# DLRM tower on one core: an eighth feature looked up on TensorE, its ids in a two-pair ring, and the dense vectors in a tile of their own

## The chip, the core and the metric

The kernel runs on one core of one Trainium2 chip. The metric is the device time of one execution in microseconds (us); less is better. Three runs of the kernel before took 424.98, 426.09 and 429.32 us, median 426.09 us. Engines are named as in the profile: PE (TensorE matmuls), PEld (its weight loads), DVE (VectorE), ACT (ScalarE), POOL (GpSimd), SP (the engine that issues most DMAs); SPq is SP's queue of DMA instructions.

## What is computed

For each of 2048 samples there are one dense vector of 128 numbers and 26 ids. Each id picks a row of 128 numbers from its own table; 12 tables have 1000 rows, the others 1250 to 125000. The dot products of all pairs of these 27 vectors (26 x 25 / 2 pairs of features, and 26 with the dense vector), together with the dense vector twice, go through three dense layers:

```
e = stack([tbl_f[ids[:, f]] for f in range(26)], axis=1)        # 2048 x 26 x 128
sd = einsum('bfd,bd->bf', e, dense)                             # 26 products with the dense vector
pairs = einsum('bfd,bgd->bfg', e, e)[:, upper triangle]         # 325 products
h = concat([dense, sd, pairs, dense], axis=1)                   # 607 columns
h = relu(h @ W_top1 + b_top1); h = relu(h @ W_top2 + b_top2); y = h @ W_top3
```

Everything is 32-bit floating point.

## The kernel before

**Tiling.** The samples go in 8 chunks (`NCHUNK`) of 256 samples (`CHUNK`), each in two halves q = 0, 1 of 128 (`Q`). The 27 vectors of a sample stand in the order `vector_order`: first the gathered features, then the dense vector, then the `SMALL` = 7 features of 1000-row tables that are looked up on TensorE.

**Gathered features.** POOL issues one indirect DMA per feature and half (L258): 19 features x 16 halves = 304. Each brings 128 rows into `rows[q]`. PE turns them by transposes (L633) in groups of up to four vectors, T0 to T4 (`TGROUPS`; the last holds the dense vector too), into a PSUM bank `psT`, and ACT copies them (`copy_transposes`) into `vec[u]`, where the 27 vectors of a sample lie side by side. POOL fetches a half one chunk ahead, as soon as the transposes have read the same place of `rows[q]`.

**Looked-up features.** A small table lies in SBUF as 8 pieces of 125 rows, split into a high part and a low part (`table_hi`, `table_lo`, made at the start by `upper` on ACT and `split` on DVE). The ids of the chunk are broadcast to all partitions (`wanted`, by SP, `load_wanted`). `onehots` on DVE compares them with the row numbers: 8 comparisons per feature in two halves of four (L540). `look_up` on PE then multiplies: 16 matmuls per feature (L614). Two features share a PSUM bank, and ACT copies the pair (`copy_pair`). The ids are loaded in two DMAs per chunk, features 0 to 3 and features 4 to 6, each into its own place, and each for the chunk after the next comparisons: in step m, SP loads the ids of chunk m + 2 as soon as DVE has used those of chunk m + 1.

**Steps.** `step(m)` runs through q = 0, 1 and in each through h = 0 to 3. On PE one h is: a look-up for chunk m + 1, if there is one (`looked_up`; at q = 1, h = 2 there is none, with 7 features), the transposes of the next half (`QUARTERS`; at h = 3 both T3 and T4), at q = 1 one of four parts of the layers of chunk m - 1 (`mlp`), and the products of chunk m (L642, `batch_products`). In the order of the program the look-ups of a step are numbered 0 to 6 here; number 4 opens the second half-step q = 1. Before step 0 comes a start in which the tables are loaded, split and used for chunk 0; the last step (`last_step`) has no look-ups. Step 6 takes another order in its second half (`late`).

**First layer.** Per 128 outputs, `mlp` adds one product with the dense vectors (L668, read out of `vec[u]`, one number in 27) and three with the pairs (L674). A 32-bit matmul is two PE instructions in the profile.

**SP's queue.** SP issues its DMAs in the order of its program and waits in that order. Per step: the dense rows and the index list of a half, the ids of that half (`load_wanted`, after a wait on `onehot_ready`), the same for q = 1, and then `through_dram(m)`: wait until all products of chunk m are copied, four stores to DRAM (L344), wait until they have landed, six loads of the pairs (L364). So `through_dram(m - 1)` runs on SP while PE is in the first part of step m, and what step m asks of SP comes after it.

Of the kernel before, what the change touches and what calls it, by code (L numbers as in the profile page):

```python
# [5 lines left out]
SMALL_ROWS = 1000  # L6
SMALL = 7

# [26 lines left out]
def dlrm_tower(nc: bass.Bass, dense, ids, small_ids, tables, w_pairs, w_top1, b_top1, w_top2, b_top2, w_top3, out):  # L35
# [29 lines left out]
    P = 128  # L65
# [23 lines left out]
    NPAIRS = (SMALL + 1) // 2  # L89
    FIRST_SMALLS = SMALL - SMALL // 2  # L90

# [52 lines left out]
    with ctx:  # L144
        def sb(name, shape, dt=fp32):
            return ctx.enter_context(nc.sbuf_tensor(name, shape, dt))
# [16 lines left out]
        table_lo = sb("table_lo", [KP, SMALL, KS * D], fp32r)  # L163
        wanted = sb("wanted", [P, SMALL, CHUNK], i32)
        row_of = sb("row_of", [P, KS])
# [111 lines left out]
        def _(sp):  # L277
# [7 lines left out]

            def load_wanted(m, i):

                a, b = ((0, FIRST_SMALLS), (FIRST_SMALLS, SMALL))[i]
                part = small_ids[a:b, bass.ds(m * CHUNK, CHUNK)]
                sp.dma_start(wanted[:, a:b, :], part.unsqueeze(0).broadcast_to([P, b - a, CHUNK]))\  # L290
                  .then_inc(wanted_ready[i], 16)

# [17 lines left out]
            def step(m, u, first, last):  # L310
# [6 lines left out]
                for q in range(Q):  # L317
                    if not last:

                        sp.wait_ge(t_full, t_fill(m, q, NT - 1) + 1)  # L320
                        load_dense(m + 1, q)
                    if more:
                        load_index(m + 2, u, q)

                        sp.wait_ge(onehot_ready, 2 * SMALL * (m + 1) + 2 * (FIRST_SMALLS, SMALL)[q])
                        if not isinstance(m, int):

                            sp.sem_inc(wanted_started, 1)
                        load_wanted(m + 2, q)
                for q in range(Q) if last else [None]:  # L330
# [46 lines left out]
            load_dense(0, 1)  # L377
            for i in range(STAGES, SMALL + 2):
                load_table(i)
            for q in range(Q):  # L380
                load_index(1, 1, q)
            for i in range(2):
                sp.wait_ge(onehot_ready, 2 * (FIRST_SMALLS, SMALL)[i])
                load_wanted(1, i)
            over_chunks(sp, step)
# [10 lines left out]
        def places(u, q, v, n):  # L396

            return vec[u][:, q * P * V:(q + 1) * P * V].rearrange("d (b v) -> d v b", v=V)[:, v:v + n, :]

        @block.scalar  # L400
        def _(act):
            def copy(o, i):
                return act.activation(o, i, ACT.Copy)  # L403
# [11 lines left out]
            def copy_transposes(m, u, q, t):  # L415

                act.wait_ge(t_full, t_fill(m, q, t) + 1)
                vs = TGROUPS[t]
                return copy(places(u, q, vs[0], len(vs)),
                            psT[t_fill(standing(m, u), q, t) % 2][:, 0:len(vs) * P].rearrange("d (v b) -> d v b", b=P))  # L420
# [89 lines left out]
        def _(dve):  # L510
# [10 lines left out]
            def onehots(m, i):  # L521

                if i in (0, FIRST_SMALLS):
                    dve.wait_ge(wanted_ready[i // FIRST_SMALLS], 16 * (m + 1))

                used = (2 * SMALL - NPAIRS) * m + 3 * (i // 2)
                for half in range(2):
# [10 lines left out]
                    for k in range(HALF):  # L538
                        o = half * HALF + k
                        last = dve.tensor_scalar(onehot[:, half, k, :], wanted[0:KP, i, :], row_of[0:KP, o:o + 1], None,  # L540
                                                 ALU.is_equal)
# [58 lines left out]
        def _(pe):  # L600
# [45 lines left out]
            def mlp(m, u, h, q=None):  # L646
# [18 lines left out]
                if h < 2:  # L665
                    for j in range(2 * h, 2 * h + 2):
                        to = layer1(m, h)[:, j % 2, samples]
                        pe.matmul(to, w1d[:, j * P:(j + 1) * P],  # L668
                                  vec[u][:, :].rearrange("d (n s v) -> d s n v", s=S, v=V)[:, :, groups, G],
                                  start=True, stop=False)  # L670
# [129 lines left out]
```

## Time and profile before

| what | value |
| --- | --- |
| three runs | 424.98, 426.09, 429.32 us |
| span of the profiled execution, first to last instruction | 422.5 us |
| median of the runs less that span | 3.6 us |
| PE busy, share of the span | 362.7 us, 86% |
| POOL busy | 290.2 us, 69% |
| DVE busy | 234.6 us, 56% |
| ACT busy | 223.8 us, 53% |
| mean DMA rate | 102 GB/s |

The profile is of one execution. Busy time leaves out the issuing of DMAs and register work, so POOL's share understates how long it is taken. Matmuls overlap, so the pace of PE is the distance between starts, not the length of one. In a timeline a row is the start in us, the length, the engine, the line, the instruction, how many, and in brackets the idle time before it and what ended it. A window row gives the busy time of each engine in a stretch, the granted clock of TensorE (1.00 is 2.4 GHz, 0.5 is 1.2 GHz), the DMA share and rate.

### The profile page before, as it was taken

How to read it: one execution, taken by the hardware profiler on the slowest of the kernel's cores; microseconds unless marked ns; L12 is line 12 of the kernel's file. 1: busy time of each engine (PE TensorE's matmuls, PEld its weight loads, DVE VectorE, ACT ScalarE, POOL GpSimd, SP SyncE). 2: the span in 40 equal slices, each digit the busy share in tenths (PEclk: the TensorE clock that was granted, in tenths of full speed). 3: DMA queues.
4: the chain of work that ended last, by engine and by line, in shares of the span. 5: the costliest groups of instructions: out<-in, count | busy, mean ns of one | idle time of the engine just before them, and what ended most of it. 6: DMA issues, size and time to landing. Idle time of an engine off the chain costs nothing.

```text
span 422.5 us, 7767 instructions
## 1 busy us (share of the span) xinstructions
PE 362.7 (86%) x2752; PEld 327.1 (77%) x2752; DVE 234.6 (56%) x634; ACT 223.8 (53%) x354; POOL 290.2 (69%) x312
## 2 busy tenths in 40 slices
PE   0368599997799999999399999998999999897987
PEld 0357498996688988898288988988888988786775
DVE  0669777885255962677126774379445862531401
ACT  1164356874346762677126774567556664565412
POOL 6777777777777777777777777777777777772000
PEclk9979999998999999999699999999999999899999
DMA  5997653554414433444513447245615532343120
GB/s 85 241 248 171 137 121 108 85 127 110 98 50 95 119 105 104 86 109 117 107 51 81 106 115 113 59 94 122 138 52 92 123 96 57 81 128 60 30 40 0
DMA packets 53581, 42.89 MB, mean 102 GB/s; under 512 B 34312, under 2 KB 47207, under 8 KB 53554
## 3 DMA queue, kind: packets, MB, share of 16 engines
q1 hardware_dynamic: 43810, 22.59, 26.9%
q0 software_dynamic: 9728, 19.94, 17.6%
q8 instruction: 16, 0.26, 0.2%
q14 instruction: 11, 0.09, 0.1%
q10 hardware_dynamic: 16, 0.01, 0.0%
HBM read 36.76 MB, written 5.76 MB: 101 GB/s over the span
## 4 chain that ended last, share of the span: by engine, by line
PE 48%; POOL 18%; DMA 9%; issue 9%; ACT 7%; SPq 5%; DVE 2%; POOLq 0%; ACTq 0%
POOL rows L258 18%; PE psT L614 17%; PE psG L642 12%; PE psM L674 6%; ACT vec L403 5%; PE psT L633 4%; PE psM L668 4%; DMA gram<-in_tbl 3%; PE psM L693 3%; DMA rows<-in_tbl,index 2%; DMA products<-gram 2%; SPq L301 2%; DVE onehot L540 1%; SPq L364 1%; SPq L344 1%
## 5 line engine op out<-in xcount | busy, mean ns | idle before, releaser
L258 POOL DMA_INDIRECT rows<-in_tbl,index x304 | 289.1, 951 | 93.4 <-issue 90.5
L403 ACT ACTIVATE vec<-psT 128x256 f32<-128x256 f32 (+2 forms) x144 | 122.1, 972 | 97.0 <-PE psT L614 67.4
L540 DVE TENSOR_SCALAR onehot<-wanted,row_of 125x256 fp32r<-125x256 int32 x448 | 140.2, 382 | 46.0 <-PE psT L614 33.9
L614 PE MATMUL psT<-onehot,table_hi 125*128 125x256 f32 x448 | 118.7, 301 | 27.6 <-DVE table_lo L518 15.7
L614 PE MATMUL psT<-onehot,table_lo 125*128 125x256 f32 x448 | 113.5, 290 | 0.0
L614 PEld LDWEIGHTS psT<-onehot,table_hi 125*128 125x128 f32 x448 | 88.6, 198 | 31.4 <-issue 24.3
L642 PE MATMUL psG<-vec 128*108 128x104 f32 x1024 | 108.9, 260 | 2.7 <-ACT vec L403 1.9
L642 PEld LDWEIGHTS psG<-vec 128*108 128x108 f32 x1024 | 105.2, 177 | 6.1 <-issue 2.2
L512 DVE COPY gram<-psG 32x208 f32<-32x208 f32 (+2 forms) x160 | 73.7, 518 | 38.5 <-PE psG L642 37.1
L614 PEld LDWEIGHTS psT<-onehot,table_lo 125*128 125x128 f32 x448 | 88.9, 199 | 0.0
L403 ACT ACTIVATE gram<-psG 32x208 f32<-32x208 f32 (+2 forms) x160 | 75.6, 552 | 19.3 <-PE psG L642 18.5
L633 PE MATMUL psT<-ident,rows 128*128 128x128 f32 x320 | 51.0, 284 | 24.8 <-DMA rows<-in_tbl,index 13.4
L633 PEld LDWEIGHTS psT<-ident,rows 128*128 128x128 f32 x320 | 37.6, 145 | 29.7 <-issue 16.4
L560 DVE SCALAR_TENSOR_TENSOR hid_lo<-psM,hid_hi 128x512 fp32r<-128x512 f32 x14 | 9.7, 692 | 77.2 <-ACT hid_hi L429 77.2
L674 PEld LDWEIGHTS psM<-pairs,w1p 118*128 118x128 f32 (+1 forms) x168 | 33.6, 200 | 17.5 <-issue 14.0
L674 PE MATMUL psM<-pairs,w1p 118*128 118x256 f32 (+1 forms) x168 | 42.3, 388 | 0.0
L668 PE MATMUL psM<-vec,w1d 128*128 128x256 f32 x56 | 30.7, 638 | 0.3 <-DMA pairs<-products 0.3
L429 ACT ACTIVATE hid_hi<-psM 128x512 fp32r<-128x512 f32 x14 | 8.4, 598 | 41.0 <-PE psM L674 41.0
L403 ACT ACTIVATE table_hi<-gram 125x1024 fp32r<-125x1024 f32 x7 | 7.5, 1068 | 20.5 <-DMA gram<-in_tbl 20.5
L693 PE MATMUL psM<-hid_hi,w_hi 128*128 128x256 f32 x64 | 13.5, 292 | 0.0
L693 PE MATMUL psM<-hid_lo,w_hi 128*128 128x256 f32 x64 | 12.8, 281 | 0.0
L693 PE MATMUL psM<-hid_hi,w_lo 128*128 128x256 f32 x64 | 12.7, 280 | 0.0
(29 smaller groups left out, 100.8 us busy)
## 6 DMA issues: line engine op xcount, KB each, us to landing
products<-gram SPq DMA_DIRECT2D x28, 175.5 KB
rows<-in_tbl,index POOLq DMA_INDIRECT x304, 2.5
wanted<-in_small_ids SPq DMA_DIRECT2D x8, 512.0 KB, 8.7
gram<-in_tbl SPq DMA_DIRECT2D x7, 448.0 KB
wanted<-in_small_ids SPq DMA_DIRECT2D x8, 384.0 KB, 6.7
pairs<-products SPq DMA_DIRECT2D x21, 104.0 KB
rows<-in_r_dense_features SPq DMA_DIRECT2D x16, 64.0 KB, 4.1
gram<-in_W_top SPq DMA_DIRECT2D x4, 256.0 KB
```

The costliest lines, as they stand in the source:

```text
L258: pool.indirect_dma_start(out=rows[q][:, v * D:(v + 1) * D], out_offset=None, in_=tables[GATHERED[v]], in_offset=bass.IndirectOffsetOnAxis ...
L301: sp.dma_start(to[p:p + n, :], table[p:p + n, :]).then_inc(staged_ready[i % STAGES], 16)
L403: return act.activation(o, i, ACT.Copy)
L512: return dve.tensor_copy(o, i)
L540: last = dve.tensor_scalar(onehot[:, half, k, :], wanted[0:KP, i, :], row_of[0:KP, o:o + 1], None, ALU.is_equal)
L560: dve.scalar_tensor_tensor(hid1_lo[:, 2 * h:2 * h + 2, :], layer1(m, h)[:, :, :], 0.0, hid1_hi[:, 2 * h:2 * h + 2, :].bitcast(fp32), ALU.m ...
L614: last = pe.matmul(psT[bank][:, i % 2 * CHUNK:(i % 2 + 1) * CHUNK], part[:, i, o * D:(o + 1) * D], onehot[:, half, k, :], start=o == 0 and ...
L633: last = pe.transpose(psT[bank][:, v % 4 * P:(v % 4 + 1) * P], rows[q][:, v * D:(v + 1) * D], ident[:, :])
L642: last = pe.matmul(psG[h % 2][0:S * V, g // 4, g % 4 * S * W:(g % 4 + 1) * S * W], mine, mine.rearrange("d (s v) -> d s v", v=V)[:, :, 0:W ...
L668: pe.matmul(to, w1d[:, j * P:(j + 1) * P], vec[u][:, :].rearrange("d (n s v) -> d s n v", s=S, v=V)[:, :, groups, G], start=True, stop=False)
L674: last = pe.matmul(to, w1p[0:end, t, j * P:(j + 1) * P], mine[0:end, t, samples], start=False, stop=t == KT - 1)
L693: last = pe.matmul(psM[0][:, j, :], w[:, i, j * P:(j + 1) * P], x[:, i, :], start=i == 0 and w is w2_hi and x is hid1_hi, stop=i == J1 - 1 ...
```

## The change

`SMALL` is 8 in place of 7: one feature fewer is gathered (18, so 288 indirect DMAs), and one more is looked up, so that every h of a step has a look-up, the one at q = 1, h = 2 among them. The last transpose group holds three vectors, two gathered ones and the dense one.

The ids of the looked-up features no longer have a place for every feature. `wanted` is a ring of two pairs: the eight features are four pairs, pair p goes to slot p mod 2. `replace_wanted(m, p)` waits until DVE has compared pair p and then loads pair p + 2 in its slot: pairs 2 and 3 of the same chunk, or pairs 0 and 1 of the next one. In `step(m)`, q = 0 replaces pairs 0 and 1 of chunk m + 1, and q = 1 pairs 2 and 3. In the start two such loads stand between the loads of the tables.

The dense vectors get a tile `dense_t[u]`: ACT copies them once more out of PSUM, with the sample order that the first layer wants, and L668 reads them there without gaps.

```diff
-SMALL = 7
+SMALL = 8
-    FIRST_SMALLS = SMALL - SMALL // 2
+    SLOTS_WANTED = 2
-        wanted = sb("wanted", [P, SMALL, CHUNK], i32)
+        wanted = sb("wanted", [P, 2 * SLOTS_WANTED, CHUNK], i32)
+        dense_t = [sb(f"dense_t{u}", [D, S, GROUPS]) for u in range(2)]
-            def load_wanted(m, i):
-                a, b = ((0, FIRST_SMALLS), (FIRST_SMALLS, SMALL))[i]
-                part = small_ids[a:b, bass.ds(m * CHUNK, CHUNK)]
-                sp.dma_start(wanted[:, a:b, :], part.unsqueeze(0).broadcast_to([P, b - a, CHUNK]))\
-                  .then_inc(wanted_ready[i], 16)
+            def load_wanted(m, pair):
+                slot = pair % SLOTS_WANTED
+                part = small_ids[2 * pair:2 * pair + 2, bass.ds(m * CHUNK, CHUNK)]
+                sp.dma_start(wanted[:, 2 * slot:2 * slot + 2, :], part.unsqueeze(0).broadcast_to([P, 2, CHUNK]))\
+                  .then_inc(wanted_ready[slot], 16)
+            def replace_wanted(m, pair):
+                sp.wait_ge(onehot_ready, 2 * SMALL * m + 4 * (pair + 1))
+                if not isinstance(m, int):
+                    sp.sem_inc(wanted_started, 1)
+                load_wanted(m + (pair + SLOTS_WANTED) // NPAIRS, (pair + SLOTS_WANTED) % NPAIRS)
...
                     if more:
                         load_index(m + 2, u, q)
-                        sp.wait_ge(onehot_ready, 2 * SMALL * (m + 1) + 2 * (FIRST_SMALLS, SMALL)[q])
-                        if not isinstance(m, int):
-                            sp.sem_inc(wanted_started, 1)
-                        load_wanted(m + 2, q)
+                    for pair in (2 * q, 2 * q + 1):
+                        if not last and (more or q == 0):
+                            replace_wanted(m + 1, pair)
                 for q in range(Q) if last else [None]:
                     through_dram(m, u, q)
...
-            for i in range(STAGES, SMALL + 2):
+            for pair in (0, 1):
+                load_table(STAGES + pair)
+                replace_wanted(0, pair)
+            for i in range(STAGES + 2, SMALL + 2):
                 load_table(i)
...
-            for i in range(2):
-                sp.wait_ge(onehot_ready, 2 * (FIRST_SMALLS, SMALL)[i])
-                load_wanted(1, i)
+            for pair in (2, 3):
+                replace_wanted(0, pair)
...
                 act.wait_ge(t_full, t_fill(m, q, t) + 1)
                 vs = TGROUPS[t]
+                if G in vs:
+                    copy(dense_t[u][:, :, q * SUBGROUPS:(q + 1) * SUBGROUPS],
+                         psT[t_fill(standing(m, u), q, t) % 2][:, (len(vs) - 1) * P:len(vs) * P].rearrange("d (n s) -> d s n", s=S))
...
-                if i in (0, FIRST_SMALLS):
-                    dve.wait_ge(wanted_ready[i // FIRST_SMALLS], 16 * (m + 1))
+                slot = i // 2 % SLOTS_WANTED
+                if i % 2 == 0:
+                    dve.wait_ge(wanted_ready[slot], 16 * (NPAIRS // SLOTS_WANTED * m + i // 2 // SLOTS_WANTED + 1))
...
-                                  vec[u][:, :].rearrange("d (n s v) -> d s n v", s=S, v=V)[:, :, groups, G],
+                        pe.matmul(to, w1d[:, j * P:(j + 1) * P], dense_t[u][:, :, groups],
                                   start=True, stop=False)
```

**SP's queue at the border of steps 0 and 1, before.** First the end of `through_dram(0)` (loads of `pairs`), then what step 1 asks for: the dense rows, the index list and four features' ids of chunk 3, then the same for the second half, with three features' ids.

```order
L364 DMA pairs<-products 104x1x256 [waits ones_ready,gram_stored]
L364 DMA pairs<-products 13x256
L364 DMA pairs<-products 104x1x256
L364 DMA pairs<-products 13x256
L364 DMA pairs<-products 104x1x256
L364 DMA pairs<-products 13x256
L284 DMA rows<-in_r_dense_features 128x128 [waits t_full]
L280 DMA index<-in_ids 128x26
L290 DMA wanted<-in_small_ids 128x4x256 [waits onehot_ready]
L284 DMA rows<-in_r_dense_features 128x128 [waits t_full]
L280 DMA index<-in_ids 128x26
L290 DMA wanted<-in_small_ids 128x3x256 [waits onehot_ready]
```

The same place now:

```order
L370 DMA pairs<-products 104x1x256 [waits ones_ready,gram_stored]
L370 DMA pairs<-products 13x256
L370 DMA pairs<-products 104x1x256
L370 DMA pairs<-products 13x256
L370 DMA pairs<-products 104x1x256
L370 DMA pairs<-products 13x256
L285 DMA rows<-in_r_dense_features 128x128 [waits t_full]
L281 DMA index<-in_ids 128x26
L291 DMA wanted<-in_small_ids 128x2x256 [waits onehot_ready] x2
L285 DMA rows<-in_r_dense_features 128x128 [waits t_full]
L281 DMA index<-in_ids 128x26
L291 DMA wanted<-in_small_ids 128x2x256 [waits onehot_ready] x2
```

The first two id loads of step 1 now bring pairs 2 and 3 of chunk 2, the chunk whose ids DVE compares in this very step; before, both loads were for chunk 3. They stand in the same place, behind the pair loads of `through_dram(0)`.

**DVE's queue in step 0, before**, from the comparisons of feature 2 to those of feature 4 of the next chunk, with the copy of a batch of products between them.

```order
L540 TENSOR_SCALAR onehot<-wanted,row_of 125x256 [waits onehot_used]
L540 TENSOR_SCALAR onehot<-wanted,row_of 125x256 x3
L540 TENSOR_SCALAR onehot<-wanted,row_of 125x256 [waits t_full]
L540 TENSOR_SCALAR onehot<-wanted,row_of 125x256 x3
...
L512 COPY gram<-psG 32x8x26 [waits gram_full0]
L512 COPY gram<-psG 64x8x26
L512 COPY gram<-psG 32x8x26 x2
L512 COPY gram<-psG 44x8x26
L540 TENSOR_SCALAR onehot<-wanted,row_of 125x256 [waits onehot_used,wanted_ready1]
```

The same place now:

```order
L552 TENSOR_SCALAR onehot<-wanted,row_of 125x256 [waits onehot_used,wanted_ready1]
L552 TENSOR_SCALAR onehot<-wanted,row_of 125x256 x3
L552 TENSOR_SCALAR onehot<-wanted,row_of 125x256 [waits t_full]
L552 TENSOR_SCALAR onehot<-wanted,row_of 125x256 x3
...
L523 COPY gram<-psG 32x8x26 [waits gram_full0]
L523 COPY gram<-psG 64x8x26
L523 COPY gram<-psG 32x8x26 x2
L523 COPY gram<-psG 44x8x26
L552 TENSOR_SCALAR onehot<-wanted,row_of 125x256 [waits onehot_used,wanted_ready0]
```

Every second feature now waits for ids. Feature 4 waits for the second load into slot 0, the one that SP issues after `through_dram(m - 1)`.

**ACT's queue at the end of a second half-step (q = 1, h = 3), before**: the copy of the last look-up, alone in its bank, then T3 and T4.

```order
L403 ACTIVATE vec<-psT 128x128 [waits t_full]
L403 ACTIVATE vec<-psT 128x128
L403 ACTIVATE vec<-psT 128x4x128 [waits t_full] x2
L440 ACTIVATE hid<-psM 1x4x64 [waits mlp_full]
L444 DMA out<-hid 1x256 [waits mlp_copied]
```

The same place now:

```order
L411 ACTIVATE vec<-psT 128x2x128 [waits t_full]
L411 ACTIVATE vec<-psT 128x2x128
L411 ACTIVATE vec<-psT 128x4x128 [waits t_full]
L411 ACTIVATE dense_t<-psT 128x4x32 [waits t_full]
L411 ACTIVATE vec<-psT 128x3x128
L451 ACTIVATE hid<-psM 1x4x64 [waits mlp_full]
L455 DMA out<-hid 1x256 [waits mlp_copied]
```

The pair's copies are twice as wide, and T4 is copied in two pieces.

## Rows read from the trace of the kernel before

**Rows 1.** The page: busy time, share of the span, count of each engine.
```profile
PE 362.7 (86%) x2752; PEld 327.1 (77%) x2752; DVE 234.6 (56%) x634; ACT 223.8 (53%) x354; POOL 290.2 (69%) x312
```
**Rows 2.** Windows, steps 1, 3, 4, 6 and last: length, busy times (count), PEclk, DMA.
```profile
84.20:135.80 51.60, 45.14 (x340) 40.70 (x341) 28.07 (x79) 26.81 (x43) 39.09 (x42) 0.97 0.41 98
181.00:234.30 53.30, 45.00 (x343) 40.51 (x342) 27.88 (x78) 26.71 (x43) 40.20 (x44) 0.94 0.40 93
234.30:279.45 45.15, 43.55 (x343) 39.17 (x342) 28.04 (x78) 26.73 (x43) 34.18 (x37) 1.00 0.51 100
324.60:369.05 44.45, 41.18 (x316) 37.68 (x314) 25.66 (x70) 26.35 (x44) 33.78 (x36) 0.96 0.34 87
369.05:422.50 53.45, 45.90 (x331) 39.01 (x329) 12.05 (x25) 22.90 (x41) 11.45 (x13) 1.00 0.23 53
```
**Rows 3.** Timeline of PE: transposes that waited for gathered rows.
```profile
102.08 1.11 PE L633 MATMUL psT<-ident,rows 128*128 128x128 f32 x4 [3.12 <-DMA rows<-in_tbl,index]
110.28 0.66 PE L633 MATMUL psT<-ident,rows 128*128 128x128 f32 x4 [2.56 <-DMA rows<-in_tbl,index]
207.43 1.11 PE L633 MATMUL psT<-ident,rows 128*128 128x128 f32 x4 [6.58 <-DMA rows<-in_tbl,index]
```
**Rows 4.** Groups by form: busy us, mean ns | idle before, releasers.
```profile
L258 POOL DMA_INDIRECT rows<-in_tbl,index x304 | 289.1, 951 | 93.4 <-issue 90.5 <-PE psT L633 1.2 <-DMA index<-in_ids 1.0
L403 ACT ACTIVATE vec<-psT 128x256 f32<-128x256 f32 x48 | 28.5, 711 | 53.0 <-PE psT L614 50.8 <-issue 2.2
L403 ACT ACTIVATE vec<-psT 128x128 f32<-128x128 f32 x16 | 5.4, 455 | 16.8 <-PE psT L614 16.7
```
**Rows 5.** Timeline of PE in step 4: look-up 4, then transposes and first layer.
```profile
252.04 0.38 PE L614 MATMUL psT<-onehot,table_hi 125*128 125x256 f32 x1
...
254.03 0.60 PE L633 MATMUL psT<-ident,rows 128*128 128x128 f32 x4
254.47 1.09 PE L668 MATMUL psM<-vec,w1d 128*128 128x256 f32 x2
255.38 1.48 PE L674 MATMUL psM<-pairs,w1p 118*128 118x256 f32 x6
256.69 1.10 PE L668 MATMUL psM<-vec,w1d 128*128 128x256 f32 x2
```
**Rows 6.** Timeline of SP's queue in step 4, which begins at 234.30.
```profile
237.13 4.41 SPq L344 DMA_DIRECT2D products<-gram  x4
245.74 4.09 SPq L364 DMA_DIRECT2D pairs<-products  x6
250.58 0.37 SPq L284 DMA_DIRECT2D rows<-in_r_dense_features  x1
...
252.00 0.38 SPq L290 DMA_DIRECT2D wanted<-in_small_ids  x1
```
**Rows 7.** The page's DMA issues: count, KB each, median us from issue to landing.
```profile
wanted<-in_small_ids SPq DMA_DIRECT2D x8, 512.0 KB, 8.7
wanted<-in_small_ids SPq DMA_DIRECT2D x8, 384.0 KB, 6.7
rows<-in_r_dense_features SPq DMA_DIRECT2D x16, 64.0 KB, 4.1
```
**Rows 8.** Timeline of DVE in step 4: the comparisons for look-up 4.
```profile
249.14 2.54 DVE L540 TENSOR_SCALAR onehot<-wanted,row_of 125x256 fp32r<-125x256 int32 x8
```
**Rows 9.** Window just after PE's idle 6.58 us.
```profile
207.43:211.53 4.10, 4.10 (x12) 3.40 (x13) 0.00 (x0) 1.19 (x1) 3.10 (x4) 0.54 0.27 71
```
**Rows 10.** Timeline of DVE in the start: splits of two tables in succession.
```profile
37.21 1.27 DVE L518 TENSOR_TENSOR table_lo<-gram,table_hi 125x1024 fp32r<-125x1024 f32 x1
...
40.97 1.27 DVE L518 TENSOR_TENSOR table_lo<-gram,table_hi 125x1024 fp32r<-125x1024 f32 x1
```
**Rows 11.** Timeline of PE: a look-up in step 6, the last first layer.
```profile
364.41 0.36 PE L614 MATMUL psT<-onehot,table_hi 125*128 125x256 f32 x1 [1.85 <-DVE onehot L540]
...
410.20 0.71 PE L668 MATMUL psG<-vec,w1d 128*128 128x128 f32 x2 [1.25 <-DMA rows<-products]
```

More of the change, by code:

```diff
@@ L539, in onehots @@
                         o = half * HALF + k
-                        last = dve.tensor_scalar(onehot[:, half, k, :], wanted[0:KP, i, :], row_of[0:KP, o:o + 1], None,
+                        last = dve.tensor_scalar(onehot[:, half, k, :], wanted[0:KP, 2 * slot + i % 2, :], row_of[0:KP, o:o + 1], None,
                                                  ALU.is_equal)
@@ L667, in mlp @@
                         to = layer1(m, h)[:, j % 2, samples]
-                        pe.matmul(to, w1d[:, j * P:(j + 1) * P],
-                                  vec[u][:, :].rearrange("d (n s v) -> d s n v", s=S, v=V)[:, :, groups, G],
+                        pe.matmul(to, w1d[:, j * P:(j + 1) * P], dense_t[u][:, :, groups],
                                   start=True, stop=False)
```

## The prediction

> **What bounds the kernel now.** I read the page first. PE is the busiest engine [rows 1], but neither its 86% nor POOL's 69% says which of them sets the time, so the next view is a window per step. Steps 2, 4 and 5 take 45.15 to 45.2 us each at full clock; one of them stands in [rows 2]. Steps 1 and 3 take 51.60 and 53.30 us at a lower mean clock. The timeline of PE tells why: transposes wait for gathered rows, 3.12, 2.56 and 6.58 us [rows 3], 12.3 us in all, and after each long pause PE is slow for a while. So PE sets the pace, and POOL holds it up now and then.
>
> POOL's own pace comes from the groups by form [rows 4]: 951 ns per indirect DMA and 90.5 us of issuing spread over the 304, 0.30 us each, so 1.25 us apiece and 304 x 1.25 = 381 us. A chunk of 38 takes 47.6 us, longer than PE's 45.15. That is why PE catches up with POOL and must wait.
>
> **The change, part by part.** A step is counted from its first look-up; [rows 2] has the starts.
>
> *POOL.* 16 DMAs fewer, 16 x 1.25 = 20 us. A chunk of 36 takes 45.1 us, so POOL no longer sets the pace of anything that takes longer than that. The waits of [rows 3] go, with the slow stretches behind them: at most 51.60 + 53.30 - 2 x 45.15 = 14.6 us. What is late next decides, and that is the ids, below.
>
> *PE.* One look-up more per step: 252.04 to 254.03, 2.0 us [rows 5]; two transposes fewer, at 0.44 us for four: -0.2. In the first layer two L668 passes take 0.91 us (254.47 to 255.38), while six L674 passes take 1.31 (to 256.69), 0.22 each [rows 5]. Both are 32-bit matmuls over 256 columns; L668 reads one number in 27, L674 reads without gaps. If the new tile lets L668 run as L674 does, each of the four per chunk falls from 0.91 to 0.44: -1.9 us. It could also gain nothing. I take -1.9, since the L674 row is the same work read as the new tile will be read.
>
> *ACT.* At the end of a step the pair copy is 711 ns wide in place of 455, twice [rows 4]: +0.5 us ahead of T4, which wants that bank, so PE waits 0.5 longer. The dense copy, about the 455 ns of the 128x128 form [rows 4], 16 times, lies beside other PE work: after T4 of q = 1 PE still has a part of the layers and a batch of products to do, and after T4 of q = 0 PE waits longer for something else, as follows. If that cover were gone it would cost up to 0.5 us per step.
>
> *DVE.* Eight comparisons more per chunk, 2.5 us [rows 8], in a slot where it had none; DVE is 56% busy [rows 1]. They run beside PE's first layer and products. Nothing.
>
> *The ids.* This is the step on which the forecast rests. Before, both id loads of a step served the next step and had a whole step to land. Now the load for pair 2 (features 4 and 5) is issued and needed in the same step, and it stands in SP's queue behind the previous chunk's trip through DRAM. [rows 6] has that queue in step 4, which begins at 234.30: stores from 237.13, pair loads from 245.74, dense rows at 250.58, ids at 252.00, 17.7 us into the step. There are six such rows, 16.2 to 17.7 us after their steps' starts; I take 17.2. Look-up 4 of the kernel before starts at 252.04 [rows 5], also 17.7 us into the step. So the ids are only asked for when they should have been compared already; DVE was ready at 249.14 [rows 8].
>
> How long they take to land: 512 KB at this place takes 8.7 us, 384 KB in the calmer second half 6.7, and 64 KB of dense rows 4.1 [rows 7]. The dense rows were issued 1.4 us ahead of the ids and land 2.7 us after the ids are issued; the 6.0 us that are left move 512 KB, so 256 KB take 3.0, and pair 2 lands after 5.7. The bounds are 4.1 and 8.7. Then DVE makes the first half of the comparisons, 2.54 / 2 = 1.3 us [rows 8], and PE starts look-up 4 at 17.2 + 5.7 + 1.3 = 24.2 us in place of 17.7: a stall of 6.5 us. The Trainium skill has a fit for one DMA on GpSimd's path, 2.0 us plus the bytes over 436 GB/s (DMA: Bandwidth & Descriptors, section on the anatomy of one DMA); an estimate by it is 2.6 us for 256 KB, a stall of 3.4 us and some 447 us in all. By the same fit 512 KB would take 3.2 us where the trace shows 8.7, so here the trace disagrees.
>
> After a pause as long PE's granted clock is 0.54 over 4.1 us [rows 9], which loses 4.1 x 0.46 = 1.9 us. It may lose less, down to nothing, if what runs then is held by something else; I take 1.9.
>
> From look-up 4 to the end of a step PE now needs 45.15 - 17.7 = 27.4 us; with 2.0 - 0.1 - 1.9 + 0.5 it is 27.9. A new step is 24.2 + 1.9 + 27.9 = 54.0 us. The next step's trip through DRAM starts with that step, so the stall does not shrink from step to step.
>
> *Step 6* has its own order. Its last look-up waited 1.85 us for DVE [rows 11], because the comparisons stood behind a batch copy; now another feature is compared in that place, and I drop the wait and 1.2 us of slow clock: 44.45 + 6.5 + 1.9 + 2.0 - 1.9 - 1.85 - 1.2 = 49.9 us.
>
> *The start.* One table more through the split and the comparisons: 40.97 - 37.21 = 3.8 us [rows 10]. The id loads that now stand between table loads hold tables 6 and 7 back on SP, while the first id loads are smaller and let the first tables land sooner; bounds 0 and 8. *Step 0* has no trip through DRAM ahead of its ids: 2.0 - 0.2 + 0.5 = +2.2 us. *The last step* gains on eight full and half first-layer pairs, but part of that stands ahead of a wait for DRAM of 1.25 us [rows 11]: -1.7.
>
> **The sum.** Steps 2, 4 and 5: 3 x 8.85 = 26.5. Step 1: 54.0 - 51.6 = 2.4. Step 3: 0.7. Step 6: 5.4. Start 3.8, step 0 2.2, last step -1.7. Together +39.3 us on the profiled span of 422.5 us: 461.8. The median of the runs, 426.09, lies 3.6 us above that span, so **465 us**.
>
> **The rivals.**
>
> - *The ids land in time* (the other side, faster). Then POOL's 20 us count: a step is 45.15 + 0.4 and up to 0.2 for the dense copy, 45.7; steps 1 and 3 lose 13.5, steps 2, 4 and 5 gain 1.6, step 6 loses 3.0, and with start, step 0 and last step it is -10.6: 416 us. It decides at one point: the load must be issued by 17.7 - 1.3 - 5.7 = 10.7 us into a step, ahead of the pair loads at 11.4 [rows 6]. For it: POOL does wait for nothing and PE does wait for POOL. Against it: SP issues in order and nothing in the change takes the trip through DRAM out of the way. Chance 0.08.
> - *The ids land sooner than I think.* At 4.1 us, as 64 KB do, the stall is 1.6 shorter: 465 - 6 x 1.6 = 456. Chance 0.13.
> - *They land as late as the big load does*, since pair 3 is issued just behind and shares the way: 3.0 more in six steps, 483 us. For it: step 3's wait of 6.58 [rows 3] fell in a stretch with exactly these loads. Chance 0.12.
> - *The first layer does not get faster*: 1.9 in six steps and 1.7 at the end, 478 us. Chance 0.06.
> - A start that is stretched by the new loads, or something unseen, holds the last 0.03. The forecast has 0.58.
>
> **Range and chances.** 447 to 481 us: below, the shorter landing and less loss by the clock together; above, the slow first layer and most of the late landing. It leaves out the case at 416 and the tail of the late one. A difference under 1%, 4.3 us, is about what three runs that spread from 424.98 to 429.32 us cannot tell from none. Faster by over 1%: 0.07, the first rival with little taken off for a partial stall. Within 1%: 0.03, a stall of some 2 us. Slower by over 1%: 0.90.
>
> **What the profile after would show.** The ids: in steps 1 to 6 DVE idle ahead of its comparisons, ended by the DMA of `wanted`, and PE idle some 6.5 us ahead of the look-up that opens q = 1, ended by DVE; SP's load of pair 2 at 17 us into the step, landing 5.7 later; granted clock near a half behind it. Steps of 54 us. POOL with waits for PE's transposes, no wait of PE for rows. The first layer: L668 two passes in 0.44 us. If look-up 4 starts 17 to 18 us into a step, the forecast is wrong at its root; if it starts near 22 or 27, the landing was mis-sized.

## The result and the profile after

The changed kernel takes **467.75 us** (median of four runs, 466.85 to 468.49), beside 425.59 us for the kernel before (four runs, 424.98 to 429.32): a ratio of 1.096, 95% interval 1.0913 to 1.1008. Forecast were 465 us and a range of 447 to 481. The profiled execution has a span of 466.7 us.

The page after: the span, the busy times that answer to [rows 1], the chain's shares by line, and the id loads that answer to [rows 7].

```profile
span 466.7 us, 8137 instructions
...
PE 375.9 (81%) x2864; PEld 353.4 (76%) x2864; DVE 254.1 (54%) x699; ACT 226.8 (49%) x371; POOL 276.2 (59%) x296
...
PE psT L626 19%; PE psG L654 12%; PE psM L685 7%; DMA wanted<-in_small_ids 7%; DMA products<-gram 7%; SPq L370 5%; SPq L350 4%; DMA gram<-in_tbl 4%; PE psT L645 4%; ACT vec L411 4%; PE psM L704 4%; ACT gram L411 3%; PE psM L680 3%; DVE onehot L552 2%; SPq L310 2%
...
wanted<-in_small_ids SPq DMA_DIRECT2D x32, 256.0 KB, 5.5
```

Every engine's share has gone down, although PE and DVE do more work than before: nobody became the bound by working more. The chain says where the time went: 7% of 466.7 us, some 33 us, is the landing of ids.

The waits, as engine, line waited for, and us in total, times, longest:

```profile
DVE onehot L552 <- DMA wanted<-in_small_ids: 54.8, 7, 8.9
...
PE psT L626 <- DVE onehot L552: 43.3, 9, 7.2
...
POOL rows L259 <- PE psT L645: 26.8, 19, 3.6
```

DVE waits for ids, PE for DVE, and POOL now for PE. No wait of PE for gathered rows, as in [rows 3], is left.

The windows of steps 0, 1, 3, 4, 6 and the last step, in the columns of [rows 2]:

```profile
52.72:90.64 37.92, 35.37 (x295) 34.59 (x295) 30.14 (x88) 22.31 (x35) 28.78 (x31) 0.92 0.49 101
90.64:142.32 51.68, 44.70 (x356) 42.21 (x355) 30.56 (x86) 27.09 (x45) 39.18 (x42) 0.97 0.41 98
196.23:250.76 54.53, 46.05 (x358) 43.29 (x356) 30.36 (x86) 27.04 (x45) 39.27 (x42) 0.91 0.40 93
250.76:305.72 54.96, 45.63 (x358) 42.99 (x356) 30.11 (x86) 27.08 (x45) 34.78 (x37) 0.91 0.39 85
360.26:411.40 51.14, 41.82 (x330) 40.14 (x328) 27.46 (x78) 26.59 (x45) 19.81 (x21) 0.93 0.28 63
411.40:466.70 55.30, 44.29 (x329) 39.55 (x327) 12.04 (x25) 22.47 (x43) 0.00 (x0) 0.94 0.19 40
```

Step 4 took 45.15 us [rows 2] and takes 54.96. One step in its order shows how. SP's queue in step 4, which begins at 250.76, answers to [rows 6]:

```profile
253.61 4.42 SPq L350 DMA_DIRECT2D products<-gram  x4
262.06 4.47 SPq L370 DMA_DIRECT2D pairs<-products  x6
267.28 0.38 SPq L285 DMA_DIRECT2D rows<-in_r_dense_features  x1
267.87 0.36 SPq L281 DMA_DIRECT2D index<-in_ids  x1
268.60 1.12 SPq L291 DMA_DIRECT2D wanted<-in_small_ids  x2
```

The ids of pair 2 are issued 17.84 us into the step, behind the stores, their landing and the pair loads. DVE in the same stretch, its last work and the comparisons for look-up 4 (they answer to [rows 8]):

```profile
263.26 2.33 DVE L523 COPY gram<-psG 32x208 f32<-32x208 f32 x5 [0.36 <-PE psG L654]
...
274.45 2.44 DVE L552 TENSOR_SCALAR onehot<-wanted,row_of 125x256 fp32r<-125x256 int32 x8 [8.86 <-DMA wanted<-in_small_ids]
```

It has nothing to do for 8.86 us; the DMA ends that. PE then, from its last products to the first layer, answers to [rows 5]:

```profile
266.78 1.68 PE L654 MATMUL psG<-vec 128*108 128x104 f32 x16
275.69 0.58 PE L626 MATMUL psT<-onehot,table_hi 125*128 125x256 f32 x1 [7.24 <-DVE onehot L552]
...
279.27 1.06 PE L645 MATMUL psT<-ident,rows 128*128 128x128 f32 x4
...
282.16 0.60 PE L680 MATMUL psM<-dense_t,w1d 128*128 128x256 f32 x2
282.60 1.46 PE L685 MATMUL psM<-pairs,w1p 118*128 118x256 f32 x6
```

Look-up 4 starts 24.93 us into the step, after 7.24 us of nothing, and takes 3.58 us to the next transposes where it took 1.99 before [rows 5]. The window from its start shows why; it has the granted clock in the place that [rows 9] has it:

```profile
275.69:279.79 4.10, 4.10 (x19) 4.10 (x20) 2.62 (x10) 0.00 (x0) 1.51 (x2) 0.50 0.51 134
```

0.50 is 1.2 GHz: PE was idle for 7.24 us and then runs 4.1 us at the lower of its two levels. After the 6.58 us in [rows 9] it had a mean of 0.54 over as long a stretch.

### The profile page after: what moved, and what is told of

The parts are those of the page before. It is cut to its first block, busy times and chain, and to the rows that moved or that the text cites. A ratio compares the mean times of both kernels' runs of the same rounds, so it can differ in the third digit from the quotient of the medians.

```text
span 466.7 us, 8137 instructions
## 1 busy us (share of the span) xinstructions
PE 375.9 (81%) x2864; PEld 353.4 (76%) x2864; DVE 254.1 (54%) x699; ACT 226.8 (49%) x371; POOL 276.2 (59%) x296
## 4 chain that ended last, share of the span: by engine, by line
PE 51%; DMA 20%; SPq 13%; ACT 8%; issue 4%; DVE 3%; ACTq 0%; DVEq 0%
PE psT L626 19%; PE psG L654 12%; PE psM L685 7%; DMA wanted<-in_small_ids 7%; DMA products<-gram 7%; SPq L370 5%; SPq L350 4%; DMA gram<-in_tbl 4%; PE psT L645 4%; ACT vec L411 4%; PE psM L704 4%; ACT gram L411 3%; PE psM L680 3%; DVE onehot L552 2%; SPq L310 2%
## 5 line engine op out<-in xcount | busy, mean ns | idle before, releaser
L259 POOL DMA_INDIRECT rows<-in_tbl,index x288 | 275.2, 956 | 109.6 <-issue 80.8
L552 DVE TENSOR_SCALAR onehot<-wanted,row_of 125x256 fp32r<-125x256 int32 x512 | 157.9, 378 | 96.3 <-DMA wanted<-in_small_ids 54.8
L626 PE MATMUL psT<-onehot,table_hi 125*128 125x256 f32 x512 | 145.1, 316 | 63.5 <-DVE onehot L552 43.3
L411 ACT ACTIVATE vec<-psT 128x256 f32<-128x256 f32 (+2 forms) x144 | 123.8, 965 | 138.2 <-PE psT L645 68.0
L626 PEld LDWEIGHTS psT<-onehot,table_hi 125*128 125x128 f32 x512 | 108.5, 212 | 67.4 <-DVE onehot L552 29.8
L626 PE MATMUL psT<-onehot,table_lo 125*128 125x256 f32 x512 | 138.5, 303 | 0.0
L626 PEld LDWEIGHTS psT<-onehot,table_lo 125*128 125x128 f32 x512 | 108.9, 213 | 0.0
L411 ACT ACTIVATE gram<-psG 32x208 f32<-32x208 f32 (+2 forms) x160 | 74.6, 544 | 18.4 <-PE psG L654 17.5
L645 PE MATMUL psT<-ident,rows 128*128 128x128 f32 x304 | 49.9, 287 | 16.3 <-ACT vec L411 15.4
L685 PE MATMUL psM<-pairs,w1p 118*128 118x256 f32 (+1 forms) x168 | 41.4, 382 | 0.0
L680 PE MATMUL psM<-dense_t,w1d 128*128 128x256 f32 x56 | 18.5, 414 | 1.8 <-DMA pairs<-products 1.8
L704 PE MATMUL psM<-hid_hi,w_hi 128*128 128x256 f32 x64 | 13.4, 291 | 0.0
```

The lines of the kernel that those rows point to most:

```text
L259: pool.indirect_dma_start(out=rows[q][:, v * D:(v + 1) * D], out_offset=None, in_=tables[GATHERED[v]], in_offset=bass.IndirectOffsetOnAxis ...
L626: last = pe.matmul(psT[bank][:, i % 2 * CHUNK:(i % 2 + 1) * CHUNK], part[:, i, o * D:(o + 1) * D], onehot[:, half, k, :], start=o == 0 and ...
L645: last = pe.transpose(psT[bank][:, v % 4 * P:(v % 4 + 1) * P], rows[q][:, v * D:(v + 1) * D], ident[:, :])
L680: pe.matmul(to, w1d[:, j * P:(j + 1) * P], dense_t[u][:, :, groups], start=True, stop=False)
L685: last = pe.matmul(to, w1p[0:end, t, j * P:(j + 1) * P], mine[0:end, t, samples], start=False, stop=t == KT - 1)
L704: last = pe.matmul(psM[0][:, j, :], w[:, i, j * P:(j + 1) * P], x[:, i, :], start=i == 0 and w is w2_hi and x is hid1_hi, stop=i == J1 - 1 ...
```

## The experiments

The theories. **A**, the forecast's: the time goes because the ids of pair 2 are asked for behind the previous chunk's trip through DRAM, in a queue that is served in order. **B**: the eighth look-up itself, its 16 matmuls and 8 comparisons, is more than PE and DVE can take. **C**: a ring of two pairs is too small whatever the order, since a place comes free too late.

| kernel | what differs | median us | ratio to the kernel before (95%) |
| --- | --- | --- | --- |
| the change | | 467.75 | 1.096 (1.0913 to 1.1008) |
| e1 | the change, ids of pair 2 asked for ahead of the pair loads | 418.05 | 0.9768 (0.9695 to 0.9841) |
| e2 | the change, these ids ahead of dense rows and index list alone | 461.67 | 1.0789 (1.0701 to 1.0877) |
| e3 | the change without the dense tile | 478.31 | 1.1156 (1.1074 to 1.1239) |
| e4 | the kernel before with the ring alone | 457.83 | 1.072 (1.0621 to 1.082) |
| e5 | the change, ids of pair 2 two DMAs later | 481.62 | 1.1245 (1.1145 to 1.1345) |
| e6 | the kernel before with the dense tile alone | 426.29 | 0.9979 (0.9936 to 1.0021) |
| e8 | e1 without the dense tile | 428.21 | 1.0004 (0.9961 to 1.0048) |
| e7 | e1 with a shorter start | 414.89 | 0.9704 (0.962 to 0.9787) |

The kernel before took 427.51 us (median of 7) beside e1 to e4 and 427.72 (of 18) beside the others; compare ratios.

**e1: only the place in SP's queue.** The same ring, the same bytes, the same work: the load of pair 2 moves from behind the trip through DRAM to between its stores and the wait for their landing.

```diff
-                        if not last and (more or q == 0):
+                        if not last and (more or q == 0) and (first or pair > 0):
                             replace_wanted(m + 1, pair)
...
                                  gram[u][V * s:V * (s + 1), s % 2, :, groups]).then_inc(gram_stored, 16)
+                if q is None and not (isinstance(m, int) and m >= NCHUNK - 2):
+                    replace_wanted(m + 2, 0)
                 sp.wait_ge(gram_stored, 16 * STORES * (run + 1))
```

> The changed kernel, but SP issues the ids of pair 2 inside the trip through DRAM of the chunk before, between its stores and the wait for their landing; ring, bytes and engines' work unchanged. Theory A (the ids are late because of their place in SP's queue): the load goes out about 8 us into a step in place of 17, lands by 14 to 16, the idle time of PE ahead of look-up 4 falls from 6.3 us to under 1 and the slow clock behind it goes; steps of about 46 us, 414 to 420 us in all. Theory B (the kernel is longer because TensorE has an eighth look-up): no change, 468 us. Theory C (a ring of two pairs is too small in any order): 455 to 468 us.

Measured: 418.05 us, ratio 0.9768. SP's queue in step 4 of e1, which begins at 223.90, then the first matmul of look-up 4, then the window of the step:

```profile
226.76 4.38 SPq L350 DMA_DIRECT2D products<-gram  x4
231.50 1.16 SPq L291 DMA_DIRECT2D wanted<-in_small_ids  x1
235.51 4.50 SPq L372 DMA_DIRECT2D pairs<-products  x6
```
```profile
241.57 0.38 PE L628 MATMUL psT<-onehot,table_hi 125*128 125x256 f32 x1
```
```profile
223.90:269.37 45.47, 43.38 (x358) 40.77 (x356) 30.52 (x86) 27.27 (x45) 34.50 (x37) 1.00 0.46 104
```

The ids are issued 7.6 us into the step; look-up 4 has no idle time ahead of it, 17.67 us into the step. Steps 1 to 5 take 45.32 to 45.84 us, at full clock, with the same 358 matmuls that took 54.96. B falls: the eighth look-up is in there. C falls: two places are enough in this order. A holds: the place of that load is the only thing that was changed.

**e2: the same load, a little earlier.** The ids of pair 2 go ahead of the dense rows and the index list of q = 0, still behind the trip through DRAM.

```diff
                 for q in range(Q):
+                    if not last and q == 0:
+                        replace_wanted(m + 1, 0)
                     if not last:
...
-                        if not last and (more or q == 0):
+                        if not last and (more or q == 0) and pair > 0:
```

> The changed kernel, but in a step SP issues the ids of pair 2 ahead of the dense rows and the index list of q = 0, so some 1.3 us earlier; nothing else moves. Theory A: PE's idle time ahead of look-up 4 falls by about as much in six steps, 459 to 461 us. If the landing is set by what is queued ahead of the load (the pair loads) and not by its issue: 467 us with a landing 1.3 us longer. Theory B: 468 us.

Measured: 461.67 us, ratio 1.0789. In the trace the load stands ahead of the dense rows (step 4 of e2 begins at 246.07):

```profile
262.51 0.43 SPq L291 DMA_DIRECT2D wanted<-in_small_ids  x1
263.24 0.36 SPq L285 DMA_DIRECT2D rows<-in_r_dense_features  x1
```

From the start of their steps, the ids of steps 1 to 6 are issued 0.35, 1.00, 1.29, 1.41, 1.71 and 0.51 us earlier than in the change, and look-up 4 starts 0.01, 0.82, 1.55, 1.43, 1.79 and 0.23 us earlier. In steps 2 to 5 PE's start follows the issue of that load nearly one to one. The load lands after 5.36 to 6.52 us (5.47 to 6.09 in the change), so the rival falls in which the loads ahead of it set the landing and the time stays at 467 us. The time is 0.7 us above A's 459 to 461.

**e5: the same load, later.** Now the dense rows and the index list of both halves go first.

```diff
-                    for pair in (2 * q, 2 * q + 1):
-                        if not last and (more or q == 0):
-                            replace_wanted(m + 1, pair)
+                for pair in range(NPAIRS):
+                    if not last and (more or pair < 2):
+                        replace_wanted(m + 1, pair)
```

> The changed kernel, but in a step SP issues the dense rows and the index list of q = 1 ahead of the ids of pair 2, so these go out later by what two more DMAs take on SP, about 1.3 us. Theory A: the stall ahead of look-up 4 grows by that in six steps, 474 to 477 us; with the run that issues them earlier this gives the price of 1 us of lateness. If the landing is set by the pair loads ahead of it: 468 us. Theory B: 468 us.

Measured: 481.62 us, more than A gave. In steps 1 to 6 the ids are 1.65, 1.15, 1.27, 1.02, 0.87 and 0.52 us later, and look-up 4 is 1.70, 1.21, 1.12, 1.26, 0.97 and 0.28 us later, so this part goes as A says, though some of it is regained behind the look-up: steps 1 to 5 are 4.0 us longer together. Most of what A had not counted is in step 0, which grew from 37.92 to 47.08 us. Of the 13.1 us by which the span grew, 9.2 are there, 4.0 in steps 1 to 5, 1.3 in the start, and step 6 and the last step take 1.4 off. SP's queue and PE in step 0:

```profile
72.37 0.33 SPq L285 DMA_DIRECT2D rows<-in_r_dense_features  x1
...
73.22 0.95 SPq L291 DMA_DIRECT2D wanted<-in_small_ids  x2
```
```profile
81.49 0.55 PE L626 MATMUL psT<-onehot,table_hi 125*128 125x256 f32 x1 [7.64 <-DVE onehot L552]
```

I had counted the two DMAs that the ids were moved behind, and not the wait that stands ahead of them: the dense rows of q = 1 wait until the transposes T4 of that half are read. In steps 1 to 6 SP comes there late, and that wait is over. In step 0 nothing holds SP up, so it stands at that wait: the ids go out at 73.22 us, where they went out at 57.88 in the change, and PE stands still for 7.64 us. It is A's mechanism once more, with another wait at the head of the queue.

**e4: the ring alone, with seven features.** The kernel before with `wanted` as two places of a pair and with `replace_wanted`; `SMALL` stays 7, and L668 reads `vec[u]`.

```diff
+    SLOTS_WANTED = 2
-        wanted = sb("wanted", [P, SMALL, CHUNK], i32)
+        wanted = sb("wanted", [P, 2 * SLOTS_WANTED, CHUNK], i32)
...
-                        sp.wait_ge(onehot_ready, 2 * SMALL * (m + 1) + 2 * (FIRST_SMALLS, SMALL)[q])
...
-                        load_wanted(m + 2, q)
+                    for pair in (2 * q, 2 * q + 1):
+                        if not last and (more or q == 0):
+                            replace_wanted(m + 1, pair)
```

> The kernel before with the ring of two pairs alone: seven looked-up features, 19 gathered, dense vectors read out of vec. Theory A: the stall ahead of look-up 4 appears as it did in the changed kernel, 6.3 us and some 2.4 us of slow clock, in steps 1 to 6, and the waits for gathered rows go: steps of 54 us, 460 to 466 us. Theory B: 426 us, since TensorE has no eighth look-up.

Measured: 457.83 us, ratio 1.072. One step of e4, and its waits for ids and for rows:

```profile
189.76:243.84 54.08, 45.61 (x344) 41.20 (x342) 28.10 (x78) 26.52 (x43) 40.84 (x44) 0.94 0.39 93
```
```profile
DVE onehot L549 <- DMA wanted<-in_small_ids: 54.0, 7, 9.2
...
PE psT L642 <- DMA rows<-in_tbl,index: 10.5, 3, 6.0
```

Steps 1 to 5 take 52.94 to 54.83 us, and in steps 2 to 6 PE stands still 5.10 to 7.51 us ahead of look-up 4: the ring alone makes the whole stall, with no eighth look-up in the kernel. The time came out 2 us below A's 460 to 466, since step 0 begins at 45.33 us where it began at 50.22 in the kernel before. The first id load is smaller (256 KB, landed after 6.26 us, in place of 512 KB after 10.09), and the first split of a table starts at 10.64 us in place of 14.37. In one point A was wrong here: the waits for rows did not all go. Three are left, one in step 0 and two in step 1, the longest 6.0 us, and in step 1 look-up 4 starts only 27.2 us in and has no idle time of its own. The change, with its 16 gathers less, has no such wait.

**e6 and e8: what the dense tile is worth.** e6 is the kernel before with `dense_t`, its copy on ACT and the read of it in the first layer; e8 is e1 without them.

```diff
+                if G in vs:
+                    copy(dense_t[u][:, :, q * SUBGROUPS:(q + 1) * SUBGROUPS],
+                         psT[t_fill(standing(m, u), q, t) % 2][:, (len(vs) - 1) * P:len(vs) * P].rearrange("d (n s) -> d s n", s=S))
...
-                                  vec[u][:, :].rearrange("d (n s v) -> d s n v", s=S, v=V)[:, :, groups, G],
+                        pe.matmul(to, w1d[:, j * P:(j + 1) * P], dense_t[u][:, :, groups],
```

> The kernel before with the tile for the dense vectors alone: seven look-ups, ids as before. TensorE does 1.9 us less per step. If POOL's 304 gathers end the last transposes as they did (385.8 us), the time is given back as waits for gathered rows: 424 to 427 us. If TensorE alone sets the time: 414 us.

> The kernel with pair 2's ids ahead of the pair loads, but the first layer reads the dense vectors out of vec again, and ACT makes no second copy. If the first layer is on the path where nothing stalls: 1.9 us more in six steps, 428 to 431 us, so slower than the kernel before or the same. If it lies beside waits: 418 us.

Measured: e6 426.29 us, ratio 0.9979, and e8 428.21 us, ratio 1.0004: neither can be told from the kernel before. e6's steps 2 and 4, and its waits:

```profile
137.88:181.20 43.32, 41.62 (x343) 39.05 (x342) 27.80 (x78) 27.03 (x45) 32.68 (x35) 1.00 0.41 104
...
225.33:276.22 50.89, 44.01 (x343) 41.41 (x342) 27.86 (x78) 27.10 (x45) 38.41 (x41) 0.93 0.46 95
```
```profile
POOL rows L259 <- issue: 90.5, 297, 0.3
...
PE psT L637 <- DMA rows<-in_tbl,index: 19.6, 7, 5.8
```

A step without a wait is 1.8 us shorter than step 4 of [rows 2], as the first layer should give. But PE then catches up with POOL more often: it waits for rows seven times, 19.6 us in all, where the kernel before does so five times, 13.4 us in all ([rows 3] has the three longest). POOL's 304 gathers set the pace, and what PE gains it waits. In e8 POOL has its 16 gathers less, and PE needs what POOL gave back:

```profile
138.22:185.87 47.65, 45.34 (x358) 40.88 (x356) 30.73 (x86) 26.96 (x43) 36.07 (x39) 1.00 0.45 102
```

This is step 2. Steps 2 to 5 take 47.31 to 47.71 us at full clock, 1.7 to 2.2 us more than the same steps of e1. So the two parts of the change are worth something only together: one lifts POOL's bound, the other PE's, and the two lie a few per cent apart.

**e3: the change without the dense tile**, the same lines taken out of the change.

> The changed kernel without the tile for the dense vectors: the first layer reads them out of vec again, ACT makes no second copy. By the term of the forecast: 0.47 us more per pair of passes, 1.9 us per step in six steps, little at the end where DRAM is waited for: 478 to 480 us. If the first layer lies beside other work: 468 us. If the second copy on ACT cost something on the path: less than 468.

Measured: 478.31 us, ratio 1.1156. Steps 1 to 5 take 54.95 to 57.41 us, 1.85 us more than those of the change on the mean: the dense tile's gain is there even beside the stall.

**e7: a version that beats the kernel before and the change.** e1 has the right order but the long start. e7 loads the tables 5 to 7 ahead of SP's wait for the comparisons of features 2 and 3, and DVE adds up the dense weights and splits the second layer's weights after the first comparisons of step 0.

```diff
-            for pair in (0, 1):
-                load_table(STAGES + pair)
-                replace_wanted(0, pair)
-            for i in range(STAGES + 2, SMALL + 2):
+            load_table(STAGES)
+            replace_wanted(0, 0)
+            for i in range(STAGES + 1, SMALL):
+                load_table(i)
+            replace_wanted(0, 1)
+            for i in range(SMALL, SMALL + 2):
                 load_table(i)
...
+            def split_weights():
...
+                            if first and q == 0 and g == 0:
+                                split_weights()
...
+                        if first and q == 0 and h == 0:
+                            dve.wait_ge(wd_ready, 1)
+                            dve.wait_ge(w2_ready, 1)
```

> The kernel with pair 2's ids ahead of the pair loads, and a start with two edits: tables 5 to 7 are loaded ahead of the wait for the comparisons of features 2 and 3, and DVE splits the second layer's weights after the first comparisons of step 0 in place of ahead of them. PE waits 4.0 and 4.7 us in the start of that kernel; if these two waits set the begin of step 0, 411 to 415 us; if something else holds it (the table loads, ACT's copies), 417 to 419 us as without them.

Measured: 414.89 us, ratio 0.9704 (0.962 to 0.9787). Step 0 begins at 45.52 us (50.17 in e1) and takes 35.2 (37.1 in e1), 6.5 us gained; steps 2 to 5 take 45.31 to 45.61 us, as in e1. Of the 6.5 us, 4.4 are given back in step 1, 49.7 us long, where PE, now earlier, meets POOL again. The interval of the ratio overlaps e1's, so it is likely, and not shown, that e7 beats e1 too. One of PE's waits in step 1:

```profile
99.26 0.55 PE L655 MATMUL psT<-ident,rows 128*128 128x128 f32 x3 [2.23 <-DMA rows<-in_tbl,index]
```

## Why the forecast came out where it did

The sum, term by term, in us against the kernel before. A measured difference is that of the two profiled executions, step for step, and rounded.

| part | forecast | measured |
| --- | --- | --- |
| start | +3.8 | +2.5 |
| step 0 | +2.2 | +3.9 |
| step 1 | +2.4 | +0.1 |
| step 2 | +8.85 | +8.8 |
| step 3 | +0.7 | +1.2 |
| step 4 | +8.85 | +9.8 |
| step 5 | +8.85 | +9.4 |
| step 6 | +5.4 | +6.7 |
| last step | -1.7 | +1.9 |
| sum | +39.3 | +44.2 |

*The ids' place in the queue*: forecast 17.2 us into the step; measured 15.4, 16.75, 17.11, 17.84, 17.28 and 16.86 in steps 1 to 6. That this is the cause, e1 and e4 show. (The kernel before has five such loads, 16.6 to 17.7 us into steps 1 to 5, and not six from 16.2 on; the middle is the same.)

*The landing*: taken 5.7 us, worked out from what 512 KB took at that place [rows 7]; measured 5.47 to 6.09, mean 5.68, for pair 2. The total is right, but its working is not borne out: it gave 2.7 us to the dense rows issued ahead and 3.0 to the bytes, and in e2, where those rows come behind the ids, the landing in steps 1 to 5 is still 5.36 to 5.85 us. So this hit is in part luck. The Trainium skill's fit of 2.0 us plus the bytes over 436 GB/s (DMA: Bandwidth & Descriptors, the section on the anatomy of one DMA), which is for GpSimd's path, gives an estimate of 2.6 us for 256 KB. The trace does not agree for these loads of SP's, and the time of some 447 us that followed from it would have been 21 us short.

*The stall*: look-up 4 forecast at 24.2 us into the step after 6.5 us of idle; measured at 22.5 to 24.9, idle 4.76 to 7.24, mean 6.28.

*The slow clock*: taken 1.9 us. From look-up 4 to look-up 5, steps 1 to 5 take 8.87 to 10.04 us; in e1, with the same work and no stall, 7.34 to 7.79. PE does the same 52 matmuls in both, without a pause in the change, and the means are 2.1 us apart. A stall here costs a third more than its own length.

*Step 1 missed by 2.3 us*: I gave all new steps the same issue time, but in step 1 the ids go out after 15.4 us. The stall is 4.76 us, the shortest.

*The first layer*: forecast 0.44 us in place of 0.91 for a pair of passes; measured 282.16 to 282.60, 0.44 us. The Trainium skill says of SBUF that accesses need at least two hits per 16-byte line for full bandwidth (SBUF — State Buffer, Specifications (TRN2), the row on cachelines), so a read of one 32-bit number in 27 would pay at every number. The trace agrees, with half the pace for that read (0.91 us for the pair of passes in [rows 5], 0.44 now). e3 and e8 price it at some 2 us per step, and e3's 478.31 us is what the rival of a first layer that does not get faster gave, 478.

*POOL*: the waits of [rows 3] are gone, as forecast, and POOL waits 26.8 us for PE's transposes. *The dense copy*: 347 ns on ACT, beside other work; at most 0.455 was allowed.

*Start and step 0* came to +6.4 together against 6.0, which is more luck than the sum shows. The start is a difference of two larger things: in e4, with the ring alone, step 0 begins 4.9 us sooner than before, and with the eighth feature and the dense tile 7.4 us later than in e4, twice the 3.8 us that I counted for one more table. It also differs from kernel to kernel: e1 and e5 have the start of the change, and their step 0 begins at 50.17 and 53.99 us. Of the 1.7 us that step 0 is over its forecast, 1.4 are clock. Its first 9.78 us run at a mean granted clock of 0.69, where the same stretch had 0.83 before, and 9.78 x 0.14 = 1.4. PE idles ahead of step 0 in both, 4.16 us before and 4.66 now, and that stretch has 0.77 in e1 and 0.85 in e2, which have the change's start, and 0.72 in e6, which has the start of the kernel before but for the dense copies. So this 1.4 is not shown to belong to the change.

*The last step is the term that failed*: -1.7 forecast, +1.9 measured, the wrong sign. I took the gain of the faster first-layer passes as a gain of the step, less a part. In the step's order PE waits for DRAM twice, and the layers stand ahead of those waits. PE, as it reaches them:

```profile
424.88 0.67 PE L680 MATMUL psM<-dense_t,w1d 128*128 128x256 f32 x2 [1.84 <-DMA pairs<-products]
...
448.50 1.02 PE L710 MATMUL psM<-hid,w 128*1 128x256 f32 x4
452.83 0.79 PE L680 MATMUL psG<-dense_t,w1d 128*128 128x128 f32 x2 [3.31 <-DMA rows<-products]
```

The last wait was 1.25 us [rows 11] and is now 3.31: PE gets there sooner, 38.1 us into the step in place of 39.9, and stands longer, since the rows come at 41.4 us into it and came at 41.2. Then the clock. The window from the end of that wait, now and then before:

```profile
452.83:458.80 5.97, 5.97 (x30) 5.97 (x31) 0.69 (x1) 0.60 (x1) 0.00 (x0) 0.55 0.00 0
...
410.20:414.80 4.60, 4.60 (x33) 4.41 (x33) 0.69 (x1) 0.60 (x1) 0.00 (x0) 1.00 0.00 0
```

PE runs at 0.55 for 5.97 us after 3.31 us of idle; after 1.25 us it was at full clock. The ten traces bear it out: in the six kernels with the dense tile this pause is 3.18 to 3.37 us and the rest of the span 12.9 to 13.95 us; in the four without it they are 1.01 to 1.29 and 12.25 us. From the end of that wait to the end of the span it is 13.84 us now and was 12.25. So the gain was not only hidden, it turned into a longer pause, and the pause cost 1.6 us of the 1.9. What I should have asked of this term, as of the others, is where PE waits next.

The sum is 4.9 us short on the span. On the median it is 2.8 short, because the median of the change lies 1.05 us above the profiled span and not 3.6, as I took over from the kernel before. That is chance: the profiled execution of the change was the longest of its four.

Of the rivals, *the ids land in time* gave 416 us if the load were issued ahead of the pair loads. The change does not do that; e1 does, and takes 418.05. *They land as late as the big load does* happened only to pair 3, whose load of the same size is issued right behind and takes 7.6 to 8.3 us; nobody waits for it.

Two things stay open: whether a place for each of the eight features, with whole steps for each load, would do better than e1, which no run has; and what sets the 5.7 us of landing.

## What to carry to other kernels

When a buffer becomes a smaller ring, write down for each reload two times: when its place in the in-order queue comes up, counting every wait ahead of it and not only the DMAs, and when its data is needed. Here one load that was moved 10 us ahead in SP's order (17.84 to 7.60 us into step 4) turned a loss of 10% into a gain of 2%. Price a stall on PE with the slow clock that follows it, and a gain on PE by what PE waits for next: where another engine's bound lies a few per cent away, or a DMA ends the next wait, the gain shows only when that is lifted too.

## What the runs showed of the hardware

- The landing of an id load shrank less than its size: 256 KB took 5.5 us in the median and 5.7 as pair 2 behind the pair loads, 384 KB took 6.7 and 512 KB 8.7 before [rows 7]. Halving the load did not halve the wait.
- In the last step PE ran 5.97 us at a granted clock of 0.55 behind a pause of 3.31 us; at the same place before, behind 1.25 us [rows 11], it was granted 1.00. So it is in all ten kernels: a lower mean clock (0.50 to 0.67 over the first 4.6 us) behind 3.18 to 3.37 us, the full one behind 1.01 to 1.29 us.
- At the lower clock a pair of passes over the dense tile takes 0.42 us in the last step (454.70 to 455.12); the read with gaps took 0.46 there at full clock (411.42 to 411.88). The gaps cost about as much as the lower clock does.
